# Matmuls on tables inside TensorE's waits, a later k step, and layer three's output scaled on ScalarE and GpSimd

## The edit

- Matmuls of the tables ident_bf and big_k (128x512 bf16) that nobody reads are put ahead of waits of TensorE: 3 + 3 in the set-up, 3 before cond, 18 before the first transposes, 4 before the first q, 16 before the first scores, all of layer one's first batch, and 8 before the last output projection.
- Layer three's k step goes from slot -21.32 to -20.71; on VectorE it then stands 0.01 slot behind it instead of 0.5.
- In layer three, but not in the last batch, ScalarE scales the output projection by the reciprocal root, and GpSimd multiplies it by the modulation before it adds it.
- A few other slots move: cond and down in layer one, the first norm in layer two, expo in layer three.

```diff
--- before.py
+++ after.py
@@ -43,19 +43,20 @@
     1: {
         "smax": -13.9, "pv": (8.3, 16.3), "rz": (8.59, 16.41), "norm": (8.44, 16.81), "neg": (-6.41, 1.59),
         "max": (-6.29, 2.84), "xT": -26.99, "q": -24.35, "stack": (-25.3, -22.08, -15.97, -16.88), "k": -22.83, "v": -12.2,
-        "load": -46, "rank": -32.95, "cond": -30.74, "squares": -28.24, "xn": -28.27, "oT": 18.5, "wo": 21.54, "yn": 23.31,
-        "yT": 24.38, "ffn": (25.73, 1.11), "down": (27.4, 1.24)},
+        "load": -46, "rank": -32.95, "cond": -30.33, "squares": -28.24, "xn": -28.27, "oT": 18.5, "wo": 21.54, "yn": 23.31,
+        "yT": 24.38, "ffn": (25.73, 1.11), "down": (27.48, 1.35)},
     2: {
-        "smax": -14.72, "pv": (9.43, 17.26), "rz": (9.93, 17.56), "norm": (15.19, 17.86), "neg": (-7.45, 1.15),
+        "smax": -14.72, "pv": (9.43, 17.26), "rz": (9.93, 17.56), "norm": (14.98, 17.86), "neg": (-7.45, 1.15),
         "max": (-6.52, 2.71), "xT": -26.47, "q": -24.49, "stack": (-23.72, -22.05, -15.9, -15.63), "k": -22.73, "v": -11.32,
         "load": -30, "coh1": -13.18, "coh2": -10.81, "coh3": -10.49, "vsum": 1.0, "sumv": 4.23, "field": 5.0, "oT": 19.5,
         "wo": 22.05},
     3: {
         "smax": -13.86, "pv": (9.2, 15.39), "rz": (9.7, 15.69), "norm": (12.06, 15.93), "neg": (-6.53, 2.22),
-        "max": (-6.13, 2.38), "xT": -26.55, "q": -23.59, "stack": (-24.46, -19.29, -15.9, -15.03), "k": -21.32, "v": -12.83,
-        "cap": -0.18, "expo": 2.6, "mod": 14.15, "oT": 16.94, "wo": 20.71, "squares": 22.54, "resid": 23.94},
+        "max": (-6.13, 2.38), "xT": -26.55, "q": -23.59, "stack": (-24.46, -19.29, -15.9, -15.03), "k": -20.71, "v": -12.83,
+        "cap": -0.18, "expo": 3.06, "mod": 14.15, "oT": 16.94, "wo": 20.71, "squares": 22.54, "resid": 23.94},
 }
-LATER = {"vector": {"q": -0.2, "k": 0.5, "ffn": 0.3, "oT": 0.5, "field": -0.34, "pv": 0.6, "coh2": 0.46, "squares": 0.41, "rz": 0.8, "norm": 1.2, "v": -0.29, "xn": 0.11, "stack": 1.16, "xT": -0.5}, "scalar": {"wo": 1.0, "pv": 0.2, "yn": -0.02, "oT": -0.25, "xn": -0.04, "ffn": -0.24, "xT": -0.33, "rz": -0.2, "k": 0.17}, "gpsimd": {"max": -0.28, "oT": -0.14, "q": -0.42, "xn": -0.41}, "sync": {"k": -0.01}}
+LATER = {"vector": {"k3": 0.01, "q": -0.2, "k": 0.5, "ffn": 0.3, "oT": 0.5, "field": -0.34, "pv": 0.6, "coh2": 0.46, "squares": 0.41, "rz": 0.8, "norm": 1.2, "v": -0.29, "xn": 0.11, "stack": 1.16, "xT": -0.5}, "scalar": {"wo": 1.0, "pv": 0.2, "yn": -0.02, "oT": -0.25, "xn": -0.04, "ffn": -0.24, "xT": -0.33, "rz": -0.2, "k": 0.17, "resid": 0.48}, "gpsimd": {"max": -0.28, "oT": -0.14, "q": -0.42, "xn": -0.41}, "sync": {"k": -0.01}}
+
 
 ONCE = {"turn": -26.0, "ortho": -33.5, "top": -30.3, "shares": -26.5}
 MIX = (-18.0, 2.0)
@@ -147,7 +148,7 @@
     for n in LAYERS:
         for b in range(NBATCH):
             at = SLOTS * ((n - 1) * NBATCH + b)
-            steps += [(at + slot + LATER.get(engine, {}).get(what, 0), n, what, k, b) for slot, what, k in plan(n)]
+            steps += [(at + slot + LATER.get(engine, {}).get(f"{what}{n}", LATER.get(engine, {}).get(what, 0)), n, what, k, b) for slot, what, k in plan(n)]
             if n == 1 and b == 0:
                 steps += [(at + slot, n, what, 0, b) for what, slot in ONCE.items()]
                 steps += [(at + MIX[0] + MIX[1] * m, n, "mix", 0, m) for m in range(1, NBATCH)]
@@ -327,6 +328,7 @@
         share_ok, field_ok, v_raw, bias_ok = ev("share_ok", 1), ev("field_ok", 1), ev("v_raw", 1), ev("bias_ok", 1)
         sq3, ms3, inv3 = ev("sq3", TC), ev("ms3", 2), ev("inv3", 1)
         beside_ok, beside_exp = ev("beside_ok", DC * BESIDE), ev("beside_exp", DC * BESIDE)
+        y_mod = ev("y_mod", 1)
         x_tail, shift_ok = ev("x_tail", TC), ev("shift_ok", 1)
         ranked_ok, mix_ok, turned_ok = ev("ranked_ok", 1), ev("mix_ok", 1), ev("turned_ok", 1)
         mod_full, down_part = ev("mod_full", 1), ev("down_part", FC)
@@ -619,19 +621,15 @@
                         dve.wait_ge(xy_ok.sem, xy_ok.at(b, 1))
                         dve.tensor_tensor(xres[:, b, :, :], acc_bank[:, :].rearrange("p (t d) -> p t d", t=TC), xres[:, b, :, :], ALU.add)\
                             .then_inc(L.x_new.sem, 1)
-                    if what == "resid":
+                    if what == "resid" and b == NBATCH - 1:
                         dve.wait_ge(mod_ok.sem, mod_ok.at(b, 1))
                         dve.wait_ge(inv3.sem, inv3.at(b, 1))
-                        if b:
-                            dve.wait_ge(L.x_new.sem, L.x_new.at(b, 0))
-                        else:
-                            dve.wait_ge(lay[2].x_new.sem, lay[2].x_new.at(NBATCH, 0))
+                        dve.wait_ge(L.x_new.sem, L.x_new.at(b, 0))
                         for t in range(TC):
                             dve.scalar_tensor_tensor(y[:, t, :], acc_bank[:, t * D:(t + 1) * D], statb[:, 2, t:t + 1], mod_a[:], ALU.mult, ALU.mult).then_inc(mod_sum.sem, 1)
-                            if b == NBATCH - 1:
-                                dve.wait_ge(shift_ok.sem, shift_ok.at(b, 1))
-                                dve.wait_ge(mod_sum.sem, mod_sum.at(b, t + 1))
-                                dve.tensor_tensor(xres[:, b, t, :], xres[:, b, t, :], y[:, t, :], ALU.add).then_inc(x_tail.sem, 1)
+                            dve.wait_ge(shift_ok.sem, shift_ok.at(b, 1))
+                            dve.wait_ge(mod_sum.sem, mod_sum.at(b, t + 1))
+                            dve.tensor_tensor(xres[:, b, t, :], xres[:, b, t, :], y[:, t, :], ALU.add).then_inc(x_tail.sem, 1)
 
                 return step
 
@@ -801,6 +799,9 @@
                             .then_inc(shift_ok.sem, 1)
                     if what == "resid" and b < NBATCH - 1:
                         pool.wait_ge(mod_sum.sem, mod_sum.at(b, 2))
+                        pool.wait_ge(mod_ok.sem, mod_ok.at(b, 1))
+                        pool.tensor_tensor(y[:], y[:], mod_a[:, :].rearrange("p (a d) -> p a d", a=1).to_broadcast([P, TC, D]), ALU.mult).then_inc(y_mod.sem, 1)
+                        pool.wait_ge(y_mod.sem, y_mod.at(b, 1))
                         pool.wait_ge(shift_ok.sem, shift_ok.at(b, 1))
                         pool.tensor_tensor(xres[:, b, :, :], xres[:, b, :, :], y[:], ALU.add).then_inc(L.x_new.sem, 1)
                     if what == "v" and n == 2:
@@ -1033,6 +1034,14 @@
                             act.wait_ge(on_field.sem, on_field.at(NBATCH, 0))
                         act.wait_ge(mod_full.sem, mod_full.at(b, 1))
                         act.copy(x_in[:], acc_bank[:, :].rearrange("p (a d) -> p a d", a=2)).then_inc(mod_ok.sem, 1)
+                    if what == "resid" and b < NBATCH - 1:
+                        act.wait_ge(inv3.sem, inv3.at(b, 1))
+                        if b:
+                            act.wait_ge(L.x_new.sem, L.x_new.at(b, 0))
+                        else:
+                            act.wait_ge(lay[2].x_new.sem, lay[2].x_new.at(NBATCH, 0))
+                        for t in range(TC):
+                            act.activation(y[:, t, :], acc_bank[:, t * D:(t + 1) * D], ACT.Copy, scale=statb[:, 2, t:t + 1]).then_inc(mod_sum.sem, 1)
                     if what == "expo":
                         tile = probs_tile(n, b, k)
                         act.wait_ge(beside_ok.sem, beside(b, k) + 1)
@@ -1111,11 +1120,19 @@
                         m = pe.matmul(banks[6][0:NBATCH, 0:S], fld_t[:, c, :], pe_t[:, c, :], start=(c == 0), stop=(c == DC - 1))
                     m.then_inc(s_fs, 1)
 
+            def busy(n, bank):
+
+                for _ in range(n):
+                    pe.matmul(bank[:, :], ident_bf[:], big_k[:, :, :].rearrange("p c s -> p (c s)"), start=True, stop=True)
+
             def once(what):
                 if what == "ortho":
+                    pe.wait_ge(s_tables, 3)
+                    busy(3, acc_bank)
                     pe.wait_ge(s_turned_t, 1)
                     pe.wait_ge(s_vch, mark["inv_c"])
                     pe.matmul(banks[3][0:C, 0:HC], turned[:], inv_c_t[:], start=True, stop=True).then_inc(s_q, 1)
+                    busy(3, acc_bank)
                     pe.wait_ge(s_vch, mark["Q"])
                     pe.matmul(banks[4][0:C, 0:1], sgn[:], ones[0:C, 0:1], start=True, stop=True).then_inc(s_sign, 1)
 
@@ -1174,12 +1192,16 @@
                         m.then_inc(head.sem, 1)
                     if what == "xT":
                         if n == 1:
+                            if b == 0:
+                                busy(18, acc_bank)
                             pe.wait_ge(xn_ok.sem, xn_ok.at(b, 2))
                         else:
                             pe.wait_ge(lay[n - 1].x_new.sem, lay[n - 1].x_new.at(b, 1))
                         bank = head.wait_free(pe, n, b, "xT")
                         transposes(bank, xn if n == 1 else xres[:, b]).then_inc(head.sem, 1)
                     if what in ("q", "k"):
+                        if n == 1 and b == 0 and what == "q":
```

(5 more changed lines are left out.)

## The program it belongs to

```python
x = x + L0(x)   # DCT projection to rank 64, scaled per batch, back to 256
x = x + L1(x)   # x + attention(16 heads of 16), then + SwiGLU(1024); both behind a conditioned RMS norm
x = x + L2(x)   # biased attention, rows scaled by a sigmoid, mixed with a field; output projection
x = x + L3(x)   # below
def L3(x):
    q, k, v = proj(Wq), proj(Wk), proj(Wv)
    scores = jnp.where(mask, -jnp.inf, einsum(q, k) * scale)
    out = einsum(softmax(scores), v).reshape(B, S, E) @ Wo.T
    rms = jnp.sqrt(jnp.mean(out * out, axis=-1, keepdims=True) + EPS)
    xn = out / rms * rms_scale
    shift, sc = jnp.split(silu(conditioning) @ Wc.T + bc, 2, axis=-1)
    return xn * (1.0 + sc[:, None, :]) + shift[:, None, :]
```

## Where the time went without the edit

| what | value |
|---|---|
| time, median of 3 (range) | 1524.66 us (1524.33 to 1525.01) |
| the profiled execution's own time, its span | 1527.45 us, 1525.7 us |
| busy in the span: PE, DVE, ACT, POOL | 94%, 72%, 50%, 25% |
| granted PE clock, 75 to 85 us and 95 to 100 us | 0.50 |
| granted PE clock, 65 to 70 us and 105 to 480 us | 1.00 |
| granted PE clock, 1515 to 1520 us | 0.50 |
| PE's wait for xn before the first transposes | 4.5 us |
| PE's wait for the first stacked heads (DMA) | 4.9 us |
| PE busy, 200 to 500 us and 1000 to 1450 us | 300.0 us, 437.9 us |

### Its profile

How to read it: one execution, slowest core, us unless ns; L and a number is a source line. 1 busy time by engine, 2 the same in 40 slices (tenths; PEclk the granted TensorE clock), 3 DMA queues, 4 the chain that set the end, 5 groups by cost and what they waited for, 6 DMA issues and landing times.

```text
span 1525.7 us, 29540 instructions
## 1 busy us (share of the span) xinstructions
PE 1433.8 (94%) x10155; PEld 1193.0 (78%) x10187; DVE 1095.5 (72%) x3672; ACT 755.4 (50%) x1667; POOL 375.7 (25%) x418
## 2 busy tenths in 40 slices
PE   2669999999999999999999999999999999999996
PEld 1457888888888888888877887887887787777774
DVE  7747666666666666665656778778778889888884
ACT  1336333434444444433334555655555666666674
POOL 7401000000000000000112332332323445454453
PEclk9879999999999999999999999999999999999997
DMA  7056233322223332232223345345355345445440
GB/s 283 1 77 87 40 50 50 50 43 50 43 38 50 50 50 49 34 61 36 43 43 78 66 64 86 64 65 85 59 72 85 73 78 97 81 75 96 80 77 15
DMA packets 101134, 100.02 MB, mean 66 GB/s; under 512 B 11494, under 2 KB 97640, under 8 KB 100346
## 3 DMA queue, kind: packets, MB, share of 16 engines
q1 hardware_dynamic: 100986, 98.14, 37.0%
HBM read 16.83 MB, written 4.19 MB: 14 GB/s over the span
## 4 chain that ended last, share of the span: by engine, by line
PE 78%; DVE 13%; issue 5%; ACT 3%; POOL 1%; DMA 1%; SPq 0%; DVEq 0%; ACTq 0%; POOLq 0%
PE bank L1271 15%; PE bank L1209 11%; PE bank L1220 10%; PE bank L1234 10%; PE bank L1130 9%; PE bank L1279 7%; PE bank L1258 5%; PE bank L1138 5%; PE bank L1146 2%; DVE c1t L553 2%; DVE rowmax L556 1%; DVE qk_lo L538 1%; DVE ot_raw L443 1%; DVE work L442 1%; PE bank L1218 1%
## 5 line engine op out<-in xcount | busy, mean ns | idle before, releaser
L1013 ACT ACTIVATE work<-bank 128x512 f32<-128x512 f32 x656 | 381.6, 598 | 189.4 <-PE bank L1220 141.1
L556 DVE TENSOR_REDUCE rowmax<-bank 128x2 f32<-128x512 f32 x512 | 335.6, 677 | 120.4 <-PE bank L1209 120.4
L1220 PE MATMUL bank<-qs,ks 98*128 98x256 f32 x1536 | 398.3, 342 | 2.5 <-DMA qs<-nm 1.1
L1209 PE MATMUL bank<-ks,qs 96*128 96x256 f32 x1536 | 339.0, 303 | 21.3 <-DVE qk_lo L538 9.8
L1220 PEld LDWEIGHTS bank<-qs,ks 98*128 98x128 f32 x1536 | 270.4, 192 | 49.8 <-issue 19.1
L1209 PEld LDWEIGHTS bank<-ks,qs 96*128 96x128 f32 x1536 | 245.1, 191 | 45.3 <-DVE qk_lo L538 13.1
L553 DVE CUSTOM_DVE_ANT_0 c1t<-bank,big_q 128x256 bf16<-128x256 f32 x512 | 192.3, 420 | 0.8
L1234 PE MATMUL bank<-work,vp 128*32 128x256 f32 x2816 | 174.7, 387 | 2.0 <-ACT work L1039 1.2
L1049 ACT ACTIVATE work<-bank 128x256 f32<-128x256 f32 x128 | 49.0, 383 | 256.4 <-PE bank L1271 256.4
L611 DVE SCALAR_TENSOR_TENSOR work<-work,bank 128x256 f32<-128x256 f32 x128 | 53.3, 417 | 114.5 <-ACT work L1049 114.0
L1279 PE MATMUL bank<-w_down,work 128*128 128x256 f32 x512 | 133.1, 382 | 0.0
(11 more groups left out here) (229 smaller groups left out, 2059.8 us busy)
## 6 DMA issues: line engine op xcount, KB each, us to landing
qs<-qk_hi SPq DMA_DIRECT2D x192, 128.0 KB, 3.9
ks<-qk_hi SPq DMA_DIRECT2D x192, 128.0 KB, 3.8
qs<-qk_lo SPq DMA_DIRECT2D x96, 128.0 KB, 4.3
ks<-qk_lo SPq DMA_DIRECT2D x96, 128.0 KB, 4.2
xres<-in_x_t SPq DMA_DIRECT2D x4, 1024.0 KB, 8.9
x_in<-in_x SPq DMA_DIRECT2D x16, 256.0 KB, 2.7
out<-xres SPq DMA_DIRECT2D x15, 256.0 KB, 3.8
qs<-nm SPq DMA_DIRECT2D x96, 16.0 KB
```

What stands on the lines that cost most here:

```text
L556: a = dve.tensor_reduce(rowmax[:, :, k:k + 1], bank[:, :].rearrange("p (t s) -> p t s", t=TC), AX, ALU.max)
L1013: act.activation(tile, scores, ACT.Exp, scale=HD ** -0.5).then_inc(L.probs.sem, 1)
L1209: m = pe.matmul(bank[:, t * S:(t + 1) * S], qs[par][0:SCORE_ROWS, k, t * P:(t + 1) * P], ks[par][0:SCORE_ROWS, k, :], start=True, stop=True)
L1220: m = pe.matmul(bank[:, c * S:(c + 1) * S], ks[par][0:SHIFTED_ROWS, k, c * P:(c + 1) * P], qs[par][0:SHIFTED_ROWS, k, :], start=not lowere ...
```

## Timing with the edit

The edit saved 0.95% of the run time.

| kernel | median us (range, runs) | ratio to the kernel before, 95% interval |
|---|---|---|
| before | 1524.49 (1523.54 to 1525.01, 4) | 1 |
| changed | 1510.11 (1508.16 to 1511.41, 4) | 0.9905 [0.9888, 0.9922] |

The change saves 14.4 us.

What follows compares the result with a forecast made beforehand. TensorE, busy 94% of the span, was taken to bound nearly everything; gains of 5.5 (start), 1.8 (end) and 4 us (layer three) sum to 11.3, less slips 10, giving 1514.7 us, range 1507 to 1521.

Steps and rivals of the forecast that it cites:

- the start: After the elimination: fills hold TensorE's clock, so the chain loses about 1.2 + 2.6 + 1.7 = 5.5 us.
- the end: Last output projection: eight matmuls at full clock take about 1.9 us instead of 3.75, gaining 1.8 us on the path.
- layer three: In 15 batches, half of TensorE's 9.2 us wait for VectorE's low part of q or k comes back, 4 us.
- slips: Whole kernel: some of the 11.3 us sum slips back into other waits, leaving 10 us.
- if the fills hold the clock: Start: condition for the 5.5 us; 18 fills fit the wait for xn, 16 the wait for the first stacked heads.
- 0.87 us for cond: Start: four cond matmuls, measured at 2.09 us, would take 0.87 us at full clock by the same ratio.
- The feared slowdown: Clock falls anyway, 34 fills overrun by 3 to 7 us, ScalarE delays probabilities: about 1530 us; chance of slower 0.04.

## Looking back

### Why the prediction was right, and where its terms were off

The change made the kernel 14.4 us faster (1524.5 to 1510.1 us, ratio 0.9905 [0.9888, 0.9922]); the forecast was 10 us, from 5.5 for the start, 1.8 for the end and 4 for layer three, less 1.3 for slips. The main cause is in layer three, in its two moved parts: k's step, and the scaling of the output. With both put back, expo's slot (ScalarE's exponentials) too, and the fills (the matmuls on tables) left in, the kernel was at 0.9974 of the kernel before, and with both in at 0.9905. That is 10.5 us, nearly three quarters of the gain; the rest, 4 us, is the fills with the slots of layers one and two. With the fills alone taken out of the changed kernel it took 7.0 us more, so the parts do not add up exactly; the intervals are about 2.5 us wide to either side. The sum came nearer than its terms: layer three was put at less than half of what it gave and the start too high, and that the two errors pull against each other was luck.

- **Layer three, forecast 4 us: the mechanism was right, the size was not.** The step said that half of TensorE's wait for VectorE's low part of q or k would come back, by taking the scaling off VectorE and putting the low part closer behind its matmuls. All of it came back: TensorE waited 9.8 us in 16 times before, 0.2 us after. In layer three every one of these waits was for k's low part, and k's new place removes them alone: with k moved and VectorE still scaling, a middle batch takes 21.93 us instead of 22.47 and the kernel gains 4.7 us. With only the scaling moved the waits stay, 4.8 us from 1230 to 1450 us where they were 6.2. The stand of VectorE before the scaling was not what held the bank up: it lies some 6 us ahead, in front of q's low part. VectorE does not wait less now: from 1050 to 1450 us it stands 20.2 us before a low part, in layer three q's, where it stood 12.1 us before the scaling. TensorE waits for no bank there, before or after.
- **What the forecast left out** is two stalls at the ends of layer three that the average wait of the middle batches does not show. Before, TensorE waited 0.9 us for rowmax near 1195 us, and 3.4 us in one piece up to 1489 us; its granted clock was then 0.73 from 1195 to 1200 us and 0.57 from 1490 to 1495 us (kernel before: the late wait, in us, times, longest; the clock's window, with the clock third from the end; and the VectorE instruction ahead of each wait, start us and us, 0.18 us long in the middle batches):

```profile
PE bank L1209 <- DVE rowmax L553: 3.4, 1, 3.4
...
1490.00:1495.00 5.00, 5.00 (x39) 3.19 (x41) 3.08 (x20) 1.78 (x3) 1.29 (x1) 0.57 0.01 2
...
1191.51 1.10 DVE L564 SCALAR_TENSOR_TENSOR negs<-rowmax,negs 128x16 fp32r<-128x16 f32 x1
...
1485.54 1.08 DVE L564 SCALAR_TENSOR_TENSOR negs<-rowmax,negs 128x16 fp32r<-128x16 f32 x1
```

With the scaling moved off VectorE the first of these instructions is back at 0.18 us and batch 0 to 1 gains 1.1 to 1.5 us. The second still takes 1.2 us, but TensorE's wait behind it is 1.1 to 1.4 us instead of 3.4, and the stretch from batch 13 to batch 14 takes 19.1 to 19.3 us instead of 23.0 to 23.5, with k in either place; the clock stays at 1.00 (without the fills it fell to 0.80 in one run, and the stretch took 20.4 us). The scaling's move alone gains 4.0 us in all, though it saves only 0.15 us in each middle batch. Of the clock's part some is chance: with layer three as before and the fills in, the clock stayed at 1.00 behind the first stall and batch 0 to 1 took 23.8 us instead of 25.3.
- **What it gives back** was not in the sum. In the last batch GpSimd's multiplication for batch 14 (1.29 us) stands ahead of a masking that the last exponentials wait for: batch 14 to 15 takes 18.4 us instead of 16.2. Every kernel with the scaling moved shows 18.3 to 18.6 here, every one without it 16.2 to 16.4.
- **The start, forecast 5.5 us: the step that failed is "if the fills hold the clock" through the last wait.** They hold it at 1.00 from 70 to 90 us, which gave cond 0.9 us and q and k their full speed: the first scores started 3.1 us earlier. (The forecast put 3.8 us here. Its 0.87 us for cond is not what its ratio gives: 2.09 us times 1.73 / 3.41 is 1.06, and cond took 1.15.) In the wait for the stacked heads the 16 fills end 2.0 us before the DMA does, and v's eight matmuls took 3.37 us, as before (3.41), where the forecast had 1.7 us of gain. The first output projection started 3.4 us earlier. In a run with both parts of layer three put back, whose start is the same code, the clock stayed up from 95 to 100 us and the projection started 5.2 us earlier, close to the 5.5 (the window's busy us and counts of PE, PEld, DVE, ACT and POOL, the granted clock, the DMA share, GB/s):

```profile
95.00:100.00 5.00, 4.96 (x29) 4.35 (x28) 3.58 (x7) 2.83 (x7) 0.00 (x0) 1.00 1.13 117
```

- **Layer one took 0.9 us back**, 0.06 us in each batch, where TensorE is hardly ever idle. It does so with the fills taken out as well, so it is not theirs. cond and down are the slots that changed there; no run put them back, so that cause is argued and not shown.
- **The end, forecast 1.8 us: right within 0.3 us.** The last projection's eight matmuls took 1.89 us instead of 3.75, and the end came 1.7 us nearer to the start of the projection. The eight fills took 2.68 us, where the forecast had 1.8, and put the first of these matmuls off by 0.3 us; so counted from the transposes ahead of it the gain is 1.5 us. Without the fills the eight matmuls took 3.06 us.
- **The feared slowdown did not come.** Of the fills only the last eight overran their wait, by 0.3 us: the clock stayed up and the 18 took 4.05 us, the 16 took 3.62. ScalarE's wait for the reciprocal root, and the scaling behind it, cost TensorE at most 0.13 us in a middle batch, a wait for the probabilities: with both parts in, no matmul waits for a bank from 1230 to 1450 us. But the small move of expo's slot, from 2.6 to 3.06, holds a larger risk than any that was named: where VectorE still scaled it cost 22 us, and in the changed kernel it is worth nothing (0.9905 with and without it).

### What to carry to other kernels

When a wait is put down to a bank's reader, first bring the read close behind the matmuls that fill the bank, before the reader's load is cut: here k's matmuls went 0.61 slot later and VectorE's read only 0.12, and this change of the table brought 4.7 us; moving 0.9 us of work a batch to two other engines brought 4.0 us. Read the first, the last and the odd batch by themselves, since one stall of 3.4 us and the low clock behind it weighed 3.7 us, as much as the waits of seven middle batches (0.53 us each). Fills keep the clock only as long as they last, so they have to reach nearly to the end of a wait, and their gain changes from run to run.

### What the runs showed of the hardware

A VectorE scalar_tensor_tensor on 128 x 16 with two SBUF inputs takes 0.18 us alone and 1.17 us where it starts just behind a GpSimd tensor_tensor of 512 columns, whose end it waits for. Which of the two it is was decided by the slot of ScalarE's exponentials, moved by 0.46 of a slot, about 0.6 us at 22.47 us for 16 slots. It repeated in 14 of layer three's batches, and the kernel with that step moved took 22 us more for the same work (ratios 1.0117 and 0.9974 to the kernel before). Most middle batches took 1.3 us more (23.77 against 22.45): 1.0 us is the longer instruction, and 0.3 us a longer stand of VectorE before its scaling. Four took 25.3 to 26.9 us, and in each of them the granted clock fell to between 0.50 and 0.79 over a stretch of 5 us; why it fell in these four and not in the others, with the same waits, stays open.
